# Attention scores from two float32r parts, exponential and maximum products issued in pairs from opposite halves of the array's rows

### What does this kernel compute?

```python
att = jnp.einsum('bthd,bsd->bhts', q, k) * scale
att = jnp.where(causal[None, None], att, -jnp.inf)
att = jax.nn.softmax(att, axis=-1)
y = jnp.einsum('bhts,bsd->bthd', att, v).reshape(Bsz, Tlen, C)
...
ft = jax.nn.sigmoid(xt @ wf.T + c @ uf.T + bf)
it = jax.nn.sigmoid(xt @ wi.T + c @ ui.T + bi)
gt = jnp.tanh(xt @ wc.T + c @ uc.T + bc)
c = ft * c + it * gt
```

### Which lines change?

Queries and keys are split into two float32r parts instead of three bfloat16 ones: 48 rows (50 with the maximum) in place of 96 (98). Heads 0 and 2 of a group lie on partitions 0 to 63, heads 1 and 3 on 64 to 127. Each slot issues a product for an exponential and, right behind it, one of the same width for a maximum of another group, which reads the other half of the rows. The matmuls that added masks go; DVE adds the mask on every width, a head at a time. The unit for an exponential of four heads of width 128 becomes two of two heads. The third parts go from POOL, the second copies from ACT. Applying the layer norms, the low part of the state and the moving of the values go from DVE to POOL, the high part of the state from DVE to ACT; a bn_aggr for each block replaces the small arithmetic of the norms on DVE. The pipeline's tables are laid out anew (48 slots in both passes).

```diff
-Q_RUNS = ((0, 0, 3), (3, 0, 2), (5, 0, 1))
-K_RUNS = ((0, 0, 3), (3, 1, 2), (5, 2, 1))
-ROWS = D * 6
+
+
+Q_RUNS = ((0, 0, 1), (1, 0, 2))
+K_RUNS = ((0, 0, 2), (2, 0, 1))
+ROWS = D * 3
+SIDE = P // 2
+SIDES = (0, 1)
...
 EXP_UNITS = [((j,), 0, 512) for j in range(4)] + [((j,), 1, 384) for j in range(4)] + \
-            [((0, 1), 2, 256), ((2, 3), 2, 256), ((0, 1, 2, 3), 3, 128)]
-MAX_UNITS = [((j,), 3, 512) for j in range(4)] + [((j,), 2, 384) for j in range(4)] + \
-            [((0, 1), 1, 256), ((2, 3), 1, 256), ((0, 1, 2, 3), 0, 128)]
+            [((0, 2), 2, 256), ((1, 3), 2, 256), ((0, 2), 3, 128), ((1, 3), 3, 128)]
+MAX_UNITS = [((j,), 3, 512) for j in (1, 0, 3, 2)] + [((j,), 2, 384) for j in (1, 0, 3, 2)] + \
+            [((1, 3), 1, 256), ((0, 2), 1, 256), ((1, 3), 0, 128), ((0, 2), 0, 128)]
 NU = len(EXP_UNITS)
...
-        parts = sb("parts", [P, 2, 3, T], BF16)
-        rest = sb("rest", [P, 2, T])
-        qs = sb("qs", [P, H, T], BF16)
-        ks = sb("ks", [P, H, T], BF16)
+        parts = sb("parts", [P, 2, 2, T], F32R)
+        qs = sb("qs", [P, H // 2, T], F32R)
+        ks = sb("ks", [P, H // 2, T], F32R)
...
+        def rows_of(j, n):
+
+            return slice(SIDE * (j % 2), SIDE * (j % 2) + n)
+
+        def pair(g, j):
+            return 2 * g + j // 2
...
                 for k, (dst, runs) in enumerate(((qs, Q_RUNS), (ks, K_RUNS))):
                     one = ph.shared and k
                     unit = 1 if one else g // 2 * 2 + k
-                    wait(sp, ph, f"written{unit}", n, 48)
-                    heads = slice(0, 1) if one else slice(g % 2 * 4, g % 2 * 4 + 4)
-                    for at, first, blocks in runs:
-                        sp.dma_start(dst[D * at:D * (at + blocks), 4 * g:4 * g + (1 if one else 4), :],
-                                     scratch[unit, first:first + blocks, :, heads, :]
-                                     .rearrange("j d g n -> (j d) g n")).then_inc(S[f"stacked{g}"], 16)
+                    wait(sp, ph, f"written{unit}", n, 32)
+                    for side in SIDES:
+                        heads = slice(0, 1) if one else slice(g % 2 * 4 + side, g % 2 * 4 + 4, 2)
+                        for at, first, blocks in runs:
+                            sp.dma_start(dst[SIDE * side + D * at:SIDE * side + D * (at + blocks),
+                                             2 * g:2 * g + (1 if one else 2), :].bitcast(F32),
+                                         scratch[unit, first:first + blocks, :, heads, :]
+                                         .rearrange("j d g n -> (j d) g n")).then_inc(S[f"stacked{g}"], 16)
 
             def max_rows(ph, n, w, g):
                 wait_freed(sp, w, OFF[f"m{g}"], f"m{g}")
...
-            def third_part(ph, n, use):
-
-                unit, at = UNIT_OF[use], ph.split.index(use)
-                wait(pool, ph, "part2", n, at + 1)
-                part = parts[:, at % 2, :, :]
-                pool.tensor_tensor(part[:, 2 if unit % 2 == 0 else 0, :], rest[:, at % 2, :], part[:, 1, :],
-                                   ALU.subtract).then_inc(S["part3"], 1)
-
-            def rstd(ph, n, name, i):
-
-                wait(pool, ph, name, n, TB + 7)
-                pool.tensor_tensor(ln_t[i][:, 2, :], ln_t[i][:, 1, :], power[:, :], ALU.pow).then_inc(S[name], 1)
-
-            def item(ph, b, use):
+            def scales(ph, n, name, i):
+
+                summed = pool.to_reg(ph.val(name, n, 2 * TB))
+                pool.wait_ge(consts, CONSTS)
+                pool.wait_ge(S[name], summed)
+                pool.tensor_scalar(rstd[i][:, :], mean_var[i][:, :, 1], EPS, None, ALU.add).then_inc(S[name], 1)
+                wait(pool, ph, name, n, 2 * TB + 1)
+                pool.tensor_tensor(rstd[i][:, :], rstd[i][:, :], power[:, :], ALU.pow).then_inc(S[name], 1)
+
+            def norm_apply(ph, n, src, dst, i, name, first):
+
+                scaled = pool.to_reg(ph.val(name, n, 2 * TB + 2))
+                pool.wait_ge(consts, CONSTS)
+                pool.wait_ge(S[name], scaled)
+                for b in range(first, first + 2):
+                    pool.tensor_scalar(dst[:, b, :], src[:, b, :], mean_var[i][:, b, 0:1], rstd[i][:, b:b + 1],
+                                       ALU.subtract, ALU.mult).then_inc(S[name], 1)
+
+            def state_low(ph, n):
+
+                wait(pool, ph, "c_new", n, 1)
+                pool.tensor_tensor(c_l[:, :, :], cell[:, :, :], c_h[:, :, :].bitcast(F32), ALU.subtract)\
+                    .then_inc(S["c_low"], 1)
+
+            def move_values(ph, n, w, g):
+
+                if g == 0:
...
+                heads = 1 if ph.shared else 4
+                src = v_next[:, :, 0:1, :] if ph.shared else v_next[:, :, 4 * g:4 * g + heads, :]
+                pool.tensor_copy(v_heads[g][:, :, 0:heads, 0:D], src).then_inc(S["v_moved"], 1)
...
-            def second_part(ph, w, use):
-                at = ph.split.index(use)
-                wait_freed(act, w, OFF[use], use)
-                act.activation(parts[:, at % 2, 1, :], rest[:, at % 2, :], ACT.Copy).then_inc(S["part2"], 1)
+                act.activation(parts[:, at % 2, 0, :], ps_w[:, w.slot(use), :], ACT.Copy,
+                               scale=SCALE if unit % 2 == 0 else 1.0).then_inc(S["part_high"], 1)
...
+            def state_high(ph, n):
+
+                wait(act, ph, "c_sum", n, 6)
+                act.activation(c_h[:, :, :], cell[:, :, :], ACT.Copy).then_inc(S["c_new"], 1)
...
                 heads, qb, width = MAX_UNITS[u % NU]
                 k = len(heads)
-                if k > 1:
-                    wait(dve, ph, "max_full", n, u + 1)
-                    dve.tensor_reduce(row_max[:, u // NU, heads[0]:heads[0] + k, qb],
-                                      ps_max[:, u % MAX_BANKS, 0:k * width].rearrange("p (h n) -> p h n", h=k),
-                                      AX.X, ALU.max).then_inc(S["max_taken"], 1)
-                    return
                 full = dve.to_reg(ph.val("max_full", n, u + 1))
-                dve.wait_ge(consts, 3 + GROUPS)
+                dve.wait_ge(consts, CONSTS)
                 dve.wait_ge(S["max_full"], full)
-                bank = ps_max[:, u % MAX_BANKS, 0:width]
-                dve.tensor_tensor_reduce(out=bank, in0=bank, in1=neg_mask[:, T - width:T], scale=1.0, scalar=LOWEST,
-                                         op0=ALU.add, op1=ALU.max,
-                                         accum_out=row_max[:, u // NU, heads[0], qb:qb + 1])\
-                    .then_inc(S["max_taken"], 1)
+                for i, j in enumerate(heads):
+                    bank = ps_max[:, u % MAX_BANKS, i * width:(i + 1) * width]
+                    ins = dve.tensor_tensor_reduce(out=bank, in0=bank, in1=neg_mask[:, T - width:T], scale=1.0, scalar=LOWEST,
+                                                   op0=ALU.add, op1=ALU.max,
+                                                   accum_out=row_max[:, u // NU, j % 2, j // 2, qb:qb + 1])
+                ins.then_inc(S["max_taken"], 1)
 
             def max_low(ph, n, w, g):
 
                 use = f"m{g}"
                 wait(dve, ph, "m_high", n, g + 1)
                 dve.scalar_tensor_tensor(out=m_part[1][:, :], in0=ps_w[0:4 * TB, w.slot(use), 0:P], scalar=-1.0,
...
-            def scores_max(ph, n, u):
+            def key_pair(ph, g, j):
+                return 2 * g if ph.shared else pair(g, j)
+
+            def score_exp(ph, u, i):
+
+                heads, kb, width = EXP_UNITS[u % NU]
+                g, j = u // NU, heads[i]
+                rows = rows_of(j, ROWS + 2)
+                return pe.matmul(ps_exp[:, E_AT[u], i * width:(i + 1) * width],
+                                 ks[rows, key_pair(ph, g, j), kb * P:(kb + 1) * P],
+                                 qs[rows, pair(g, j), T - width:T], start=True, stop=True)
+
+            def score_max(ph, u, i):
 
                 heads, qb, width = MAX_UNITS[u % NU]
-                g = u // NU
-                if u % NU == 0:
-                    wait(pe, ph, f"stacked{g}", n, 96)
-
-                wait(pe, ph, "max_taken", n, u - MAX_BANKS + 1)
-                for i, j in enumerate(heads):
-                    bank = ps_max[:, u % MAX_BANKS, i * width:(i + 1) * width]
-                    ins = pe.matmul(bank, qs[0:ROWS, 4 * g + j, qb * P:(qb + 1) * P],
-                                    ks[0:ROWS, 4 * g if ph.shared else 4 * g + j, 0:width], start=True,
-                                    stop=len(heads) == 1)
-                    if len(heads) > 1:
-                        ins = pe.matmul(bank[:, width - P:width], ident_b[:, :], neg_mask[:, T - P:T], start=False,
-                                        stop=True)
-                ins.then_inc(S["max_full"], 1)
-
-            def scores_exp(ph, n, u):
-
-                heads, kb, width = EXP_UNITS[u % NU]
-                g = u // NU
-                if u % NU == 0:
```

(188 more changed lines are left out.)

51 lines of the change are left out of this document (17 added, 34 removed), and 67 rows, old and new, of tables (OFF, RATES, TABLES).

### What does the profiler show before the change?

One profiled execution on the slowest core, in us unless ns is written; L12 is line 12 of the kernel. 1 busy time (PEld: TensorE's weight loads), 2 busy tenths in 40 slices (PEclk: granted clock), 3 DMA queues, 4 the chain that ended last, 5 costly groups with the idle time before them and its releaser, 6 DMA issues.

```text
span 4615.0 us, 112499 instructions
## 1 busy us (share of the span) xinstructions
PE 4297.2 (93%) x31120; PEld 2782.0 (60%) x31120; DVE 3406.1 (74%) x9165; ACT 2494.3 (54%) x4963; POOL 1699.4 (37%) x3343
## 2 busy tenths in 40 slices
PE   4999999999999999997899999999999999999920
PEld 2666666666666666665466666666666666666520
DVE  6788888888888888873777777777777777777522
ACT  2555556655566555552455555555555565555511
POOL 2333333333333333332343443433443344343224
PEclk7999999999999999997899999999999999999965
DMA  3223222232232322321444444443443444443257
GB/s 90 73 73 86 70 80 79 71 85 72 78 84 67 83 76 74 85 65 55 124 115 116 113 119 114 120 120 109 118 118 109 118 119 110 114 119 109 66 189 270
DMA packets 358519, 468.10 MB, mean 101 GB/s; under 512 B 54305, under 2 KB 307233, under 8 KB 358433
## 3 DMA queue, kind: packets, MB, share of 16 engines
q1 hardware_dynamic: 358432, 467.07, 35.5%
HBM read 286.53 MB, written 178.26 MB: 101 GB/s over the span
## 4 chain that ended last, share of the span: by engine, by line
PE 91%; issue 4%; POOL 2%; DVE 2%; DMA 1%; ACT 0%; SPq 0%; POOLq 0%; DVEq 0%; ACTq 0%
PE ps_w L940 39%; PE ps_y L1035 15%; PE ps_max L1004 14%; PE ps_exp L1020 13%; PE ps_w L956 6%; PE ps_max L1008 3%; PE ps_w L1060 1%; POOL x_in L565 0%; POOL xn L565 0%; PE ps_w L989 0%; POOL x_res L565 0%; DVE wh L704 0%; DVE ps_max L776 0%; DVE wl L706 0%; ACT probs L632 0%
## 5 line engine op out<-in xcount | busy, mean ns | idle before, releaser
L513 POOL TENSOR_SCALAR_AFFINE_SELECT probs<-probs 128x128 f32<-128x128 f32 (+2 forms) x2816 | 1072.2, 387 | 2088.8 <-ACT probs L632 2055.0
L632 ACT ACTIVATE probs<-ps_exp 128x512 f32<-128x512 f32 (+1 forms) x2816 | 1468.6, 560 | 595.4 <-PE ps_exp L1020 478.1
L776 DVE CUSTOM_DVE_ANT_0 ps_max<-ps_max,neg_mask 128x512 f32<-128x512 f32 (+1 forms) x2048 | 1269.1, 633 | 409.1 <-PE ps_max L1004 400.9
L1004 PE MATMUL ps_max<-ks,qs 96*128 96x512 bf16 (+3 forms) x4096 | 1057.3, 307 | 36.8 <-DVE row_max L776 23.1
L1020 PE MATMUL ps_exp<-qs,ks 98*128 98x512 bf16 (+3 forms) x4096 | 927.5, 302 | 2.1 <-ACT probs L632 2.0
L1035 PE MATMUL ps_y<-probs,v_sb 128*32 128x512 f32 (+3 forms) x8192 | 765.4, 446 | 4.6 <-POOL probs L513 4.5
L1004 PEld LDWEIGHTS ps_max<-ks,qs 96*128 96x128 bf16 x4096 | 379.8, 98 | 564.2 <-issue 259.5
L768 DVE TENSOR_REDUCE row_max<-ps_max 128x2 f32<-128x512 f32 (+1 forms) x768 | 511.0, 686 | 249.5 <-PE ps_max L1008 248.9
L644 ACT ACTIVATE gate<-ps_w,col 128x512 f32<-128x512 f32 x384 | 264.4, 689 | 658.4 <-PE ps_w L940 658.4
L1020 PEld LDWEIGHTS ps_exp<-qs,ks 98*128 98x128 bf16 x4096 | 345.7, 98 | 314.3 <-issue 115.0
L940 PE MATMUL ps_w<-tT_h,wh 128*128 128x512 f32 x768 | 358.1, 466 | 3.3 <-DVE tT_l L759 3.3
(11 more groups left out here) (113 smaller groups left out, 7131.7 us busy)
## 6 DMA issues: line engine op xcount, KB each, us to landing
scratch<-parts SPq DMA_DIRECT2D x576, 128.0 KB
qs<-scratch SPq DMA_DIRECT2D x256, 192.0 KB, 3.1
qs<-scratch SPq DMA_DIRECT2D x256, 128.0 KB, 3.1
x_dram<-x_new SPq DMA_DIRECT2D x64, 512.0 KB, 4.5
ks<-scratch SPq DMA_DIRECT2D x128, 192.0 KB, 3.5
x_in<-x_dram SPq DMA_DIRECT2D x40, 512.0 KB, 6.2
x_res<-x_dram SPq DMA_DIRECT2D x40, 512.0 KB, 4.5
x_in<-x SPq DMA_DIRECT2D x32, 512.0 KB, 4.5
```

The source lines that it names most:

```text
L513: pool.affine_select(out=pr, in_=pr, compare_op=ALU.is_ge, fill=0.0, base=0, pattern=[[0, k], [1, P]], channel_multiplier=-1).then_inc(S[" ...
L632: act.activation(probs[:, P_AT[u], 0:used], ps_exp[:, E_AT[u], 0:used], ACT.Exp)\
L776: dve.tensor_tensor_reduce(out=bank, in0=bank, in1=neg_mask[:, T - width:T], scale=1.0, scalar=LOWEST, op0=ALU.add, op1=ALU.max, accum_out ...
L1004: ins = pe.matmul(bank, qs[0:ROWS, 4 * g + j, qb * P:(qb + 1) * P], ks[0:ROWS, 4 * g if ph.shared else 4 * g + j, 0:width], start=True, st ...
```

### How long did it take before?

| | us |
|---|---|
| median of 3 executions (lowest to highest) | 4613.28 (4611.19 to 4613.32) |
| the profiled execution, time / span | 4616.72 / 4615.0 |
| PE busy / share of the span | 4297.2 / 93% |
| DVE busy / share | 3406.1 / 74% |
| ACT busy / share | 2494.3 / 54% |
| GpSimd (POOL) busy / share | 1699.4 / 37% |
| 2300 to 3300 us (pass B): PE, DVE, ACT, POOL busy | 1000.0, 759.49, 578.58, 400.72 |
| 1000 to 2000 us (pass A): PE, DVE, ACT, POOL busy | 999.65, 816.12, 583.62, 358.29 |
| 4480 to 4615 us (last stage): PE, DVE busy | 0.0, 28.18 |
| DVE, applying the two layer norms (lines 753) | 95.2 and 90.7 |
| DVE, the two parts of the recurrent state (lines 848, 853) | 63.7 and 77.5 |
| DVE, moving the values (line 807) | 67.5 |
| POOL, third parts of queries and keys (line 521) | 267.2 |
| DVE, small arithmetic of the norms (lines 737 to 746, 896 instructions) | 162.0 |
| PE, values times probabilities (line 1035, 8192 products), busy / mean of one | 765.4 / 0.446 |
| PE, load of 128x128 float32r weights (line 940), mean of one | 0.188 to 0.193 |
| mean granted clock of TensorE | 0.964 |

### What was predicted before the run?

The prediction took TensorE to bound both passes. From 4613 us it took 400 us for cheaper scores and added 60 us of waits for DVE: about 4270 us, range 4080 to 4460, with 0.87 for faster by over 0.2%.

### What happened to the run time?

Slower: a run takes 7.7% more time than it did.

The change made the kernel slower: 4966.59 us (median of 4, 4964.19 to 4971.0) against 4613.3 us (4611.19 to 4619.37). The ratio is 1.0765, 95% interval 1.0746 to 1.0783.

What follows compares the result with a forecast made beforehand.

Steps and rivals of the forecast that it cites:

- A pair costs 0.24 us, so TensorE gives back 400 us.: Scores on TensorE: 4096 overlapping pairs, limited by two weight loads of 0.12 us, cost 983 us instead of 1384.
- the chain's 30%, 1384 us: Score and mask products on TensorE before the change: 30% of the span, about 1384 us, from which the saving was counted.
- POOL rises, but stays under 60%.: GpSimd (POOL) gets busier with the change but stays under 60%; no time was added for it.
- DVE takes 60 us back.: With two banks for maxima and strictly paired issue, TensorE waits for DVE more often; 60 us allowed.
- not 3460: DVE's load after the change: near 3460 us, some 90% of a steady stretch shortened by 400 us.
- forecast 432 and 298: The 2048 masked maxima that DVE gains: about 432 and 298 ns, by the slope between the two forms.
- 50 were forecast: DVE's net added work: 1036 us gained for 511 of plain maxima, less 557 leaving, plus some 82 for bn_aggr.
- The strongest way to the other side: Scores on TensorE: halves do not overlap, 190 ns loads exposed, 8192 products cost 1556 us; near 4800 us; slower given 0.10.

### Why was the prediction wrong?

It forecast 4270 us; the kernel took 4966.59, 7.65% slower than before.

**The main cause.** Two costs of about equal size. First, TensorE's work did not shrink: what the halves of the array gain by overlapping was lost at the borders between half-array and whole-array products. Run over the whole array, with nothing overlapping, the same float32r products gave 4989.76 us, so pairing was worth 0.5% at most. With bfloat16 operands over the whole array instead (the scores themselves left out), 150 us came back. Second, the norm of the tokens on GpSimd: put back on DVE alone, it gave 144 us. With both, the kernel took 4640.17 us, 326 of the 353 us lost. What the change should have gained beyond that is not back: the mask products that went had taken some 124 us (2048 at 0.058 us), so an estimated 150 us of other costs remain, among them 81.3 us in which TensorE waits for DVE's maxima.

**"A pair costs 0.24 us, so TensorE gives back 400 us."** This step failed. It priced a pair by the spacing of equal products and took the neighbours' time as fixed. The overlap came as assumed: the two products of a pair start 0.01 us apart and so do their two loads. Pairs that follow each other directly do so at 0.16, 0.22, 0.28 and 0.34 us for 128, 256, 384 and 512 columns (medians), 0.25 on the average of the four, so inside a run the price was near, though not the same at any width. But most runs are of one or two pairs, and the weights of the first pair are not loaded ahead while whole-array products run. The Trainium skill, page "TensorEngine Tiling (Array Packing)", section "Key Properties", states that a change of tiling mode, other than a change of tile, drains TensorE; the trace agrees, with loads that start only at 1208.01 and 1208.44 us, where the mode changes, and 0.11 us ahead elsewhere.

In the median of the changed kernel's trace a lone pair of 512 columns takes 0.43 us up to the next product, the linear product ahead of a pair 0.33 us, the first one behind 0.34. Over the whole array two such products took 0.47 us between linear products, and the linear products 0.23 ahead and 0.24 behind: there the pair gains 0.04 us and its neighbours lose 0.2. Behind the products with the values, where two took 0.57 us over the whole array, the pair gains more; over the whole kernel it comes to nearly nothing. Against the kernel before, with bfloat16 scores, the border behind is not new (0.37 us then); the one ahead (0.24 then) and those at the transposes are.

The scores took 18.4 and 18.1 us a step in the two passes, not 15.4 (64 pairs of 0.24) and against 19.3 and 19.0 before; linear products and transposes grew by 3.6 and about 2 us. Little of that growth is the lower clock behind the waits: with the tokens' norm back on DVE, without these waits, linear products and transposes still took 36.6 and 40.3 us a step, against 37.3 and 40.5. The saving was also counted from too much: the chain's 30%, 1384 us, is more than the 19.3 and 19.0 us a step that the scores took before from start to start, an estimated 1226 us in 64 steps, so that even at 0.24 us a pair some 240 us would have come back.

**Narrow float32r products.** At 0.24 us a pair the narrow products were bound to get dearer, as two bfloat16 products of 128 columns had taken 0.12 us before; a pair of that width took 0.16 us behind another. Over the whole array, products of 128 columns followed each other at 0.11 us in float32r and at 0.06 us in bfloat16; half as many rows did not help, since the loads of a half-array pair last 0.18 to 0.19 us each as well. The Trainium skill, page "TensorE: Matmul & The Clock Gate", section "Weight-path perf modes — Fast Weight Load (FWL) and DoubleRow", gives no gain of fast weight load for fp32 and a gain for bf16; the two spacings agree.

**"POOL rises, but stays under 60%."** True (45%), but the sum put nothing down for the move to GpSimd, and this is the second step that failed. A norm of one block took 1.23 us on GpSimd against 0.42 on DVE, four of them lie between the first product's residual and the transposes, and TensorE takes its work in order: it idled 2.75 and 2.09 us a step for them. Behind the wait of 2.59 us at 1214 us the granted clock fell from 1.00 to 0.50 for some 3 us, so that this wait cost more than its length. Over the whole run the norm on DVE brought back 144 us, for 156.2 us of such waits.

**"DVE takes 60 us back."** The wait for DVE hardly came in the changed kernel: TensorE waited 14.9 us for DVE's maxima, while DVE was busy 3225.5 us, not 3460, and idled 1018 us for TensorE's products. It came once TensorE was held less: 81.3 us with both costs above taken away. The shapes were priced rightly (448 and 314 ns, forecast 432 and 298), and so was the sum of the lengths: DVE's instructions add up to 4025 us before and 4078 after, some 52 more where 50 were forecast. But busy time counts instructions that overlap once, the overlap grew from 619 to 852 us, and the prediction added lengths to the busy time.

**The strongest way to the other side** named 4800 us by halves that do not overlap. The kernel came out on that side, but by another road: the halves overlap, and the borders and GpSimd cost the time.

What stays open: what makes up the rest of the estimated 150 us beside the waits for DVE's maxima, and how the 150 us that bfloat16 operands brought back split between borders and float32r loads in the pairs. Grouping the pairs of two slots, which cut the runs of pairs from 37 and 33 to 24 a step, gave 5220.48 us, because the score banks ran full, and so did not price a border by itself.

### What carries over to other kernels?

Packing half-array products should pay in long runs of them (not run here; inside a run a pair of 512 columns took 0.34 us, where two whole-array products at 0.235 take 0.47). Read from the trace how many products stand between two changes to the whole array, and price the border on both neighbours (here about 0.1 us each, against whole-array products of the same type, with a run of one or two pairs) before counting the overlap. Look for the borders that are already there: here the one behind the scores was, with products of another type. An engine at 45% busy can still set the end: when work moves to a slower engine, look at what waits for its result in order, not at its share. And test a part by itself with the smallest move: both norms back on DVE gave 47 us, the one that mattered 144.

### What did the runs show of the hardware?

- Products on opposite halves of the rows, and their weight loads, start 0.01 us apart or less, while the first load behind a change between half and whole array starts together with its product (0.11 us ahead of it otherwise).
- Whole-array products of 128 columns follow each other at 0.11 us in float32r and at 0.06 us in bfloat16; over 48 or 50 rows a float32r load lasts as long (0.19 us) as over 128.
- A float32r linear product of 512 columns takes 0.23 us from start to start among its like; as the first behind scores it took 0.37 us behind bfloat16 ones over the whole array, 0.34 behind float32r pairs, 0.24 behind float32r ones over the whole array.
- tensor_scalar over 128x256 float32 takes 1.23 us on GpSimd and 0.41 to 0.44 us on DVE.
